# A two-layer language tower on one core: the second softmax's maxima as biases of eight short exponentials with accumulated sums, and the first norm on VectorE

## The chip, the cores and the metric

The kernel runs on 1 core of one Trainium2 chip. The metric is device time in microseconds (us) of one execution. Engines are named PE (TensorE matmul; PEld is its weight load), DVE (VectorE), ACT (ScalarE), POOL (GpSimd) and SP (SyncE, which issues DMAs here).

## The reference, cut to what matters

128 sequences of 128 tokens; every row is gathered from a table (256 columns), goes through a banded attention with 16 heads of 64, and then through a second block with its own attention (16 heads of 16, softmax over the keys of a transposed score matrix), two L2 norms and a gelu.

```python
def _layernorm(x, axis=-1, eps=1e-05):
    m = jnp.mean(x, axis=axis, keepdims=True)
    v = jnp.var(x, axis=axis, keepdims=True)
    return (x - m) / jnp.sqrt(v + eps)
...
    def _L0_ffn_ref(x, Wq, Wk, Wv, Wo, Wff):
...
        q = split_heads(x @ Wq)
        k = split_heads(x @ Wk)
        v = split_heads(x @ Wv)
        scores = jnp.einsum('bqd,bkd->bkq', q, k) / jnp.sqrt(jnp.asarray(D, x.dtype))
        attn = jax.nn.softmax(scores, axis=-1)
        out = jnp.einsum('bkq,bkv->bqv', attn, v)
        z = out.reshape(B, H, S, dh).transpose(0, 2, 1, 3).reshape(B, S, L)
        z = z @ Wo
        z = _l2_normalize(z)
        z = z @ Wff
        z = _l2_normalize(z)
        z = jax.nn.gelu(z, approximate=False)
        return z
    h = _L0_tok_ref(x, L0_tok_weight)
    h = h + _L0_attn_ref(_layernorm(h, axis=-1), ...)
    h = h + _L0_ffn_ref(_layernorm(h, axis=-1), ...)
```

## The kernel before, in words

The sequences go four at a time: 32 groups. One iteration has eight steps, numbered 0 to 7, and is a software pipeline: while a step does one tile of the first attention of a group (`sm`: scores on AB, exponential `e_f`, `pv`, `o`), it also does projections of the next group (`k`, `q`, `v`), and the second block (`wo`, `x2T`, `qk2`, `s2`, `z`, `wf`) of the one before. The table AT gives each job its step; FIRST and SECOND give the order of the jobs in the two halves of a step, one list for even and one for odd steps. Each engine runs its own program in that order, and semaphores tie them together.

Nearly every job leaves a 128x512 result on one of the four banks of `ring` in PSUM. It is taken off in two halves: ACT writes the fp16 rounding (`taken`: k_hi, q_hi, v_hi, oT_hi, ...), and DVE writes what the rounding left (`rest`: k_lo, ...). PE may start a job only when the job before it on the same bank has been taken off (`done`, in `job`). The banks come round about every four jobs. So `wf` of step 3 takes the bank of `qk2` of step 3, `v` of step 4 that of `z` of step 4, `k` of step 0 that of `v` of step 7, and `wo` of step 0 that of `o` of step 7; `wo` of step 6 needs the data of `o` of step 5.

The second softmax handles eight heads per step (`s2`, tile EF of two PSUM banks, one only, called scores2). PE makes the scores (`scores2`), DVE takes the negative row maxima (neg_max2, L769), PE adds them to the scores with two matmuls of 512 columns against the identity, as the last thing of the step (`less_max2`, L966), ACT then takes one exponential over all 1024 columns at the start of the next step (`exp2`, L569), and DVE sums it there (`sums`, L730). Every second step `sums` goes on to the reciprocal and scales v2 by it (v2n, L740).

The first norm of the next group: DVE makes mean and variance in step 1 (`first_norm`), POOL the power -0.5 and four shifts (L429, L432), ACT the four normalised tiles `xn` in step 2 (`normed`, L576: two in the middle, two at the end), which PE transposes in step 3 (`xT`, L840).

Of the kernel before, what the change touches and what calls it, by code (L numbers as in the profile page):

```python
# [8 lines left out]
ALU = mybir.AluOpType  # L9
# [10 lines left out]
def tower_kernel(nc, tok, table, wq, bq, wk, bk, wv, bv, wo, bo, wq2, wk2, wv2, wo2, wff, out):  # L20
# [88 lines left out]
    with ctx:  # L109
# [3 lines left out]
        def sem(name):  # L113
            return ctx.enter_context(nc.semaphore(name))
# [133 lines left out]
        ln1_rs = sem("ln1_rs")  # L248
        ln1_sh = sem("ln1_sh")
        xn_ok = sem("xn_ok")  # L250
# [19 lines left out]
        s2_ps = sem("s2_ps")  # L270
        s2_less = sem("s2_less")
        m2_ok = sem("m2_ok")
        f_exp = sem("f_exp")
        f_sum = sem("f_sum")
        r2_ok = sem("r2_ok")
# [80 lines left out]
        def _(pool):  # L356
# [34 lines left out]
            def iteration(it, live):  # L391
                for s in range(STEPS):
# [93 lines left out]
        def _(act):  # L486
# [85 lines left out]
            def normed(it, d, t):  # L572

                act.wait_ge(ln1_sh, count(it, 1, d, 1))
                ge(act, made["xT"], count(it, T // 2, d, 0))
                nc.scalar.activation(xn[:, t], rows[:, t], ACT.Identity, scale=rstd[:, 0, t:t + 1],  # L576
                                     bias=shift[:, 0, t:t + 1]).then_inc(xn_ok, 1)

            def iteration(it, live):
                for s in range(STEPS):  # L580
                    for d, v in before(s, live, "s2"):
                        exp2(it, d, v)
                    for kind, d, n in jobs(s, live, 0):
                        if kind != "wo":
                            taken(it, kind, d, n)
                    for d, t in before(s, live, "wo"):
# [3 lines left out]
                                             bias=shift[:, 1, t:t + 1]).then_inc(x2_ok, 1)  # L590
                    if s == 2 and -1 in live:
                        normed(it, -1, 0)
                        normed(it, -1, 1)
                    if s == 4 and 2 in live:
# [6 lines left out]
                    for d, w in at("sm", s, live):  # L601
                        act.wait_ge(st_ps, count(it, W, d, w + 1))
                        ge(act, e_l, count(it, W, d, w - 1))
                        nc.scalar.activation(e_f[:, w % 2].rearrange("p b c n -> p b (c n)"), AB[:], ACT.Exp,  # L604
                                             scale=SCALE1).then_inc(e_exp, 1)
                    for kind, d, n in jobs(s, live, 1):
                        if kind != "pv":
                            taken(it, kind, d, n)
                    if s == 2 and -1 in live:
                        normed(it, -1, 2)  # L610
                        normed(it, -1, 3)
                    if (it, s) in SETUP:
# [7 lines left out]
        def _(dve):  # L620
# [94 lines left out]
            def first_norm(it):  # L715
# [9 lines left out]
                nc.vector.tensor_scalar(rstd[:, 0], mv[:, 0, :, 1], LN_EPS, None, ALU.add).then_inc(ln1_eps, 1)  # L725

            def sums(it, d, v):
                t, c = v // 2, v % 2
                dve.wait_ge(f_exp, count(it, 2 * W, d, 2 * v + 2))
                nc.vector.tensor_reduce(out=sum2[:, t % 2, c * 8:(c + 1) * 8], in_=f[:, t % 2, c], op=ALU.add,  # L730
                                        axis=AX.X).then_inc(f_sum, 1)
                if c == 0:
                    return
                dve.wait_ge(f_sum, count(it, W, d, v + 1))
                nc.vector.reciprocal(rsum2[:, t % 2], sum2[:, t % 2]).then_inc(r2_ok, 1)
# [11 lines left out]
            def iteration(it, live):  # L747
                for s in range(STEPS):
# [17 lines left out]
                    for d, v in at("s2", s, live):  # L766
                        dve.wait_ge(s2_ps, count(it, W, d, v + 1))
                        ge(dve, s2_less, count(it, W, d, v - 1))
                        nc.vector.tensor_reduce(out=neg_max2[:, v % 2], in_=EF[:].rearrange("p b (c n) -> p b c n", c=4),  # L769
                                                op=ALU.max, axis=AX.X, negate=True).then_inc(m2_ok, 1)  # L770
                    for kind, d, n in jobs(s, live, 1):
                        if kind != "v2":
                            rest(it, kind, d, n)
                    if SETUP.get((it, s)) == "wv":
                        lows("wv")
# [6 lines left out]
        def _(pe):  # L782
# [163 lines left out]
            def scores2(it, d, v):  # L946

                t, c = v // 2, v % 2
                if c == 0:
                    pe.wait_ge(qk2_in[t % 2], 16 * (2 * (it - d) + t // 2 + 1))  # L950
                if v == 0 and it - d == 0:
                    pe.wait_ge(c_ok, 1)
                    pe.wait_ge(wf_high, 2)
                ge(pe, f_exp, count(it, 2 * W, d, 2 * v))
                for m in range(4):
                    for b in range(2):
                        r = slice(b * HALF, (b + 1) * HALF)
                        ins = MM(EF[:, b, m * P:(m + 1) * P], qk2T[r, t % 2, 1, 4 * c + m], qk2T[r, t % 2, 0, 4 * c + m],  # L958
                                 start=m == 0, stop=False, skip_group_check=True)
                ins.then_inc(s2_ps, 1)  # L960

            def less_max2(it, d, v):

                pe.wait_ge(m2_ok, count(it, W, d, v + 1))
                for b in range(2):
                    ins = MM(EF[:, b], ident_b[:], neg_max2[:, v % 2, b].unsqueeze(2).broadcast_to([P, 4, P]),  # L966
                             start=False, stop=True, skip_group_check=True)
                ins.then_inc(s2_less, 1)

            def iteration(it, live):  # L970
                for s in range(STEPS):
# [22 lines left out]
                    for kind, d, n in jobs(s, live, 1):  # L994
                        job(it, kind, d, n)
                    for d, v in second:
                        less_max2(it, d, v)

# [30 lines left out]
```

## Time and profile before

| | us |
|---|---|
| median of 3 runs (range) | 2989.05 (2988.03 to 2990.57) |
| the profiled execution's own time | 2990.47 |
| its span, first to last instruction | 2988.7 |
| PE busy | 2910.0 (97%) |
| DVE busy | 2335.1 (78%) |
| POOL busy | 1954.6 (65%) |
| ACT busy | 1817.3 (61%) |

Granted TensorE clock, mean over the span: 0.992 of full speed. The time is that of the core; the span leaves out 1.8 us around the program. Busy PE time counts modelled ends, so neighbouring matmuls overlap in it: what a matmul takes from the engine is the distance of its start to the next one's start. The same holds for ACT and DVE, whose next instruction starts before the last one has ended.

### The profile page before, as it was taken

The numbers are of one execution on the slowest core, as the hardware profiler recorded it, in microseconds if no ns is written. First come the engines' busy times: TensorE is split into PE (matmuls) and PEld (weight loads), VectorE is DVE, ScalarE is ACT, GpSimd is POOL, SyncE is SP. The second block draws the span as 40 slices with busy tenths as digits, with TensorE's granted clock in tenths as the row PEclk, the third lists the DMA queues.
The fourth block names the chain that finished last, engine by engine and source line by source line (L and its number), as shares of the span: only waits on it lengthen the run. The fifth ranks groups of instructions, "written<-read, shape, count | busy, mean of one in ns | idle before, by whom it ended". The sixth has DMA issues, their size and how long they took to land. (4 is left out here: it accounts for less than half of the span.)

```text
span 2988.7 us, 90545 instructions
## 1 busy us (share of the span) xinstructions
PE 2910.0 (97%) x37583; PEld 1878.4 (63%) x37583; DVE 2335.1 (78%) x3949; ACT 1817.3 (61%) x3344; POOL 1954.6 (65%) x2137
## 2 busy tenths in 40 slices
PE   7999999999999999999999999999999999999985
PEld 3666666666666666666666666666666666666652
DVE  4777888878888878888878888778788877887774
ACT  4556666566665566665666666666665666665653
POOL 5756666667666666666676666666666666667661
PEclk9999999999999999999999999999999999999997
DMA  2022222222212222212222212222212221222211
GB/s 89 23 44 41 34 46 42 44 48 40 37 41 48 44 45 43 37 37 51 44 44 44 37 37 51 44 44 35 46 37 46 49 44 30 51 37 44 44 39 41
DMA packets 308314, 128.92 MB, mean 43 GB/s; under 512 B 280233, under 2 KB 298946, under 8 KB 307906
## 3 DMA queue, kind: packets, MB, share of 16 engines
q1 hardware_dynamic: 295618, 89.56, 16.1%
q0 software_dynamic: 12288, 33.57, 5.4%
q8 instruction: 299, 4.90, 0.7%
q14 instruction: 109, 0.89, 0.1%
HBM read 39.20 MB, written 16.78 MB: 19 GB/s over the span
## 5 line engine op out<-in xcount | busy, mean ns | idle before, releaser
L412 POOL TENSOR_TENSOR e_lo<-e_f,e_hi 128x1024 f16<-128x1024 f32 x256 | 545.8, 2132 | 22.0
L604 ACT ACTIVATE e_f<-scores 128x1024 f32<-128x1024 f32 x256 | 263.0, 1027 | 283.6 <-PE scores L927 269.9
L791 PE MATMUL ring<-xT_hi,w_hi 128*128 128x512 f16 x1024 | 389.6, 380 | 4.1 <-DVE k_lo L673 1.6
L535 ACT ACTIVATE q_hi<-ring,bias_qk 128x512 f16<-128x512 f32 x256 | 176.1, 688 | 355.7 <-PE ring L791 355.7
L791 PE MATMUL ring<-xT_lo,w_hi 128*128 128x512 f16 x1024 | 389.6, 380 | 0.0
L791 PE MATMUL ring<-xT_hi,w_lo 128*128 128x512 f16 x1024 | 389.6, 380 | 0.0
L398 POOL TENSOR_SCALAR_AFFINE_SELECT e_f<-e_f 128x1024 f32<-128x1024 f32 x256 | 281.8, 1101 | 143.3 <-ACT e_f L604 143.0
L769 DVE TENSOR_REDUCE neg_max<-scores 128x8 bf16<-128x1024 f32 x256 | 312.4, 1220 | 2.3 <-PE scores L958 1.8
L673 DVE SCALAR_TENSOR_TENSOR q_lo<-ring,bias_qk,q_hi 128x512 f16<-128x512 f32 x256 | 191.8, 749 | 155.2 <-ACT q_hi L535 152.8
L730 DVE TENSOR_REDUCE sum<-f 128x8 f32<-128x1024 f32 x256 | 309.3, 1208 | 4.8 <-ACT f L569 4.8
L752 DVE TENSOR_REDUCE neg_max<-scores 128x8 bf16<-128x1024 f32 x256 | 310.7, 1214 | 0.0
L409 POOL CAST e_hi<-e_f 128x1024 f16<-128x1024 f32 x256 | 265.5, 1037 | 51.0 <-POOL e_f L403 51.0
L791 PE MATMUL ring<-wo_hi,oT_hi 128*128 128x256 f16 x1024 | 279.1, 273 | 0.9 <-DVE oT_lo L683 0.9
L791 PE MATMUL ring<-wo_hi,oT_lo 128*128 128x256 f16 x1024 | 279.1, 273 | 0.0
L791 PE MATMUL ring<-wo_lo,oT_hi 128*128 128x256 f16 x1024 | 279.1, 273 | 0.0
L569 ACT ACTIVATE f<-scores 128x1024 f32<-128x1024 f32 x256 | 263.1, 1028 | 10.5 <-issue 5.4
L442 POOL TENSOR_TENSOR rstd<-rstd,pow_half 128x1 f32<-128x1 f32 x128 | 72.0, 563 | 293.9 <-DVE rstd L712 293.9
L535 ACT ACTIVATE k_hi<-ring,bias_qk 128x512 f16<-128x512 f32 x256 | 176.0, 687 | 136.1 <-PE ring L791 136.1
L673 DVE SCALAR_TENSOR_TENSOR k_lo<-ring,bias_qk,k_hi 128x512 f16<-128x512 f32 x256 | 192.1, 750 | 85.1 <-ACT k_hi L535 84.7
L678 DVE TENSOR_TENSOR v_lo<-ring,v_hi 128x512 f16<-128x512 f32 x256 | 177.0, 691 | 102.4 <-ACT v_hi L538 102.4
L538 ACT ACTIVATE v_hi<-ring 128x512 f16<-128x512 f32 x256 | 152.9, 597 | 155.7 <-PE ring L791 155.7
L791 PE MATMUL ring<-v_hi,e_hi 128*128 128x66 f16 x2048 | 216.4, 195 | 3.8 <-issue 2.8
(152 smaller groups left out, 8586.4 us busy)
## 6 DMA issues: line engine op xcount, KB each, us to landing
out_dram<-y SPq DMA_DIRECT2D x32, 512.0 KB, 4.3
rows<-in_L_tok_weight_dram,idx POOLq DMA_INDIRECT x128
res<-in_L_tok_weight_dram,idx POOLq DMA_INDIRECT x128
qk2T<-qk SPq DMA_TRANSPOSE x128, 4.7
idx<-in_x_dram SPq DMA_DIRECT2D x64, 2.0 KB, 3.4
f<-in_L_attn_Wk_dram SPq DMA_DIRECT2D x1, 1024.0 KB, 5.1
f<-in_L_attn_Wq_dram SPq DMA_DIRECT2D x1, 1024.0 KB, 6.4
qk2T<-in_L_attn_Wo_dram SPq DMA_DIRECT2D x1, 1024.0 KB, 9.3
```

The lines of the kernel that those rows point to most:

```text
L398: nc.gpsimd.affine_select(out=ef, in_=ef, compare_op=ALU.is_ge, fill=0.0, base=0, pattern=[[0, 2 * C4], [1, P]], channel_multiplier=-1).th ...
L409: nc.gpsimd.tensor_copy(e_hi[:, w % 2].rearrange("p b c n -> p (b c n)"), e_f[:, w % 2].rearrange("p b c n -> p (b c n)")).then_inc(e_h, 1)
L412: nc.gpsimd.tensor_tensor(e_lo[:, w % 2].rearrange("p b c n -> p (b c n)"), e_f[:, w % 2].rearrange("p b c n -> p (b c n)"), e_hi[:, w % 2 ...
L535: nc.scalar.activation(hi[:, n], b, ACT.Identity, bias=bias_qk[:, w, n:n + 1]).then_inc(high[kind], 1)
L569: nc.scalar.activation(f[:, t % 2, c].rearrange("p (b m) n -> p b (m n)", b=2), EF[:], ACT.Exp, scale=SCALE2).then_inc(f_exp, 2)
L604: nc.scalar.activation(e_f[:, w % 2].rearrange("p b c n -> p b (c n)"), AB[:], ACT.Exp, scale=SCALE1).then_inc(e_exp, 1)
L673: nc.vector.scalar_tensor_tensor(out=lo[:, n], in0=b, scalar=bias_qk[:, w, n:n + 1], in1=hi[:, n], op0=ALU.add, op1=ALU.subtract).then_inc ...
L678: nc.vector.tensor_tensor(v_lo[:, t, hs, 0:HD], b.rearrange("p (h d) -> p h d", d=HD), v_hi[:, t, hs, 0:HD], ALU.subtract).then_inc(done[k ...
L730: nc.vector.tensor_reduce(out=sum2[:, t % 2, c * 8:(c + 1) * 8], in_=f[:, t % 2, c], op=ALU.add, axis=AX.X).then_inc(f_sum, 1)
L752: nc.vector.tensor_reduce(out=neg_max[:, w % 2], in_=AB[:].rearrange("p b (c n) -> p b c n", c=C4), op=ALU.max, axis=AX.X, negate=True).th ...
L769: nc.vector.tensor_reduce(out=neg_max2[:, v % 2], in_=EF[:].rearrange("p b (c n) -> p b c n", c=4), op=ALU.max, axis=AX.X, negate=True).th ...
L791: ins = MM(dst, x, w, start=n == 0, stop=n == 3 * len(a) - 1, skip_group_check=True)
```

## The change

The matmuls that add the maxima are gone. DVE scales neg_max2 (now fp32, eight columns) to bias2 right behind the maximum. ACT takes eight exponentials of 128 columns, each with its own column of bias2 as the bias and with the row sum accumulated into sum2: two behind the step's q_hi, two behind its v_hi, four behind its oT_hi, in the step of the scores and no longer in the next one. DVE's sum is gone. The first norm's four tiles xn go from ACT to DVE, at the end of step 2, as subtract and multiply with mean and rstd; POOL's four shifts are gone.

```diff
-        neg_max2 = sb("neg_max2", [P, 2, 2, 4], BF16)
+        neg_max2 = sb("neg_max2", [P, 8], F32)
+        bias2 = sb("bias2", [P, 8], F32)
...
-                        pool.wait_ge(ln1_rs, count(it, 1, -1, 1))
-                        for t in range(T):
-                            sh = nc.gpsimd.tensor_scalar(shift[:, 0, t:t + 1], mv[:, 0, t, 0:1], rstd[:, 0, t:t + 1],
-                                                         -1.0, ALU.mult, ALU.mult)
-                        sh.then_inc(ln1_sh, 1)
...
-            def exp2(it, d, v):
+            def exp2(it, d, v, some):
 
                 t, c = v // 2, v % 2
-                act.wait_ge(s2_less, count(it, W, d, v + 1))
+                act.wait_ge(m2_ok, count(it, W, d, v + 1))
                 ge(act, made["z"], count(it, T, d, t - 1))
-                nc.scalar.activation(f[:, t % 2, c].rearrange("p (b m) n -> p b (m n)", b=2), EF[:], ACT.Exp,
-                                     scale=SCALE2).then_inc(f_exp, 2)
...
+                ge(act, r2_ok, count(it, T, d, t - 1))
+                for h in some:
+                    ins = nc.scalar.activation(f[:, t % 2, c, h], EF[:, h // 4, h % 4 * P:(h % 4 + 1) * P], ACT.Exp,
+                                               scale=SCALE2, bias=bias2[:, h:h + 1],
+                                               accum_out=sum2[:, t % 2, c * 8 + h:c * 8 + h + 1])
+                ins.then_inc(f_exp, 1)
...
+                    places = {"q": (range(0, 2), range(0, 2)), "v": (range(2, 4), range(2, 4)), "o": (range(4, 8), range(4, 8))}
...
+            def normed(it):
+
+                dve.wait_ge(ln1_rs, count(it, 1, -1, 1))
+                ge(dve, made["xT"], count(it, T // 2, -1, 0))
+                for t in range(T):
+                    nc.vector.tensor_scalar(xn[:, t], rows[:, t], mv[:, 0, t, 0:1], rstd[:, 0, t:t + 1], ALU.subtract,
+                                            ALU.mult).then_inc(xn_ok, 1)
+
             def sums(it, d, v):
                 t, c = v // 2, v % 2
-                dve.wait_ge(f_exp, count(it, 2 * W, d, 2 * v + 2))
-                nc.vector.tensor_reduce(out=sum2[:, t % 2, c * 8:(c + 1) * 8], in_=f[:, t % 2, c], op=ALU.add,
-                                        axis=AX.X).then_inc(f_sum, 1)
...
                         dve.wait_ge(s2_ps, count(it, W, d, v + 1))
-                        ge(dve, s2_less, count(it, W, d, v - 1))
...
+                        dve.wait_ge(m2_raw, count(it, W, d, v + 1))
+                        ge(dve, f_exp, count(it, 3 * W, d, 3 * v))
+                        nc.vector.tensor_scalar(bias2[:], neg_max2[:], SCALE2, None, ALU.mult).then_inc(m2_ok, 1)
...
-                ge(pe, f_exp, count(it, 2 * W, d, 2 * v))
+                ge(pe, f_exp, count(it, 3 * W, d, 3 * v))
...
-            def less_max2(it, d, v):
-
-                pe.wait_ge(m2_ok, count(it, W, d, v + 1))
-                for b in range(2):
-                    ins = MM(EF[:, b], ident_b[:], neg_max2[:, v % 2, b].unsqueeze(2).broadcast_to([P, 4, P]),
-                             start=False, stop=True, skip_group_check=True)
-                ins.then_inc(s2_less, 1)
```

On PE, at the end of a step, the four transposes of `o` were followed by the two matmuls of 512 columns and then by the next step's first matmuls on AB; before:

```order
L791 MATMUL ring<-w1_hi,xT_hi 128x512
L791 MATMUL ring<-w1_lo,xT_hi 128x512
L791 MATMUL ring<-w1_hi,xT_lo 128x512
L869 MATMUL ring<-ident,o_f 128x128 x4
L966 MATMUL scores2<-neg_max2,ident_b 128x512 x2
L914 MATMUL scores1<-ident_h,band 128x4x64 x4
```

The two of L966 are gone and the next step follows the transposes; nothing else on PE changes place.

On ACT, from q_hi of step 3 into step 4, the step that also has the gelu (y<-z2,inv between two table loads); before:

```order
L535 ACTIVATE q_hi<-ring,bias_qk 128x512
L538 ACTIVATE v_hi<-ring 128x8x64
L542 ACTIVATE oT_hi<-ring 128x512
L569 ACTIVATE f<-scores2 128x1024
L526 ACTIVATE x2T_hi<-ring 128x256
L535 ACTIVATE k_hi<-ring,bias_qk 128x512
L599 ACT_TABLE_LOAD
L599 ACTIVATE y<-z2,inv 128x256 x4
L604 ACT_TABLE_LOAD
```

and now, where every row of f is also followed by a read of its accumulated sum:

```order
L529 ACTIVATE q_hi<-ring,bias_qk 128x512
L565 ACTIVATE f,sum2<-scores2,bias2 128x128 x2
L532 ACTIVATE v_hi<-ring 128x8x64
L565 ACTIVATE f,sum2<-scores2,bias2 128x128 x2
L536 ACTIVATE oT_hi<-ring 128x512
L565 ACTIVATE f,sum2<-scores2,bias2 128x128 x4
L520 ACTIVATE x2T_hi<-ring 128x256
L529 ACTIVATE k_hi<-ring,bias_qk 128x512
L585 ACT_TABLE_LOAD
L585 ACTIVATE y<-z2,inv 128x256 x4
```

Four exponentials now stand ahead of oT_hi that were none before, and four instead of one behind it.

On DVE, from oT_lo of step 2 into step 3 (neg_max is the first attention's maximum, qk2 the remainder of the qk2 job); before:

```order
L683 TENSOR_TENSOR oT_lo<-ring,oT_hi 128x512
L752 TENSOR_REDUCE neg_max<-scores1 128x8
L687 TENSOR_TENSOR qk2<-ring,qk2 128x2x16x16
L673 SCALAR_TENSOR_TENSOR k_lo<-ring,bias_qk,k_hi 128x512
L663 TENSOR_TENSOR xT_lo<-ring,xT_hi 128x2x2x128 x2
L730 TENSOR_REDUCE sum2<-f 128x8
L769 TENSOR_REDUCE neg_max2<-scores2 128x8
L693 RECIPROCAL rsum<-ring 128x8
```

and now:

```order
L676 TENSOR_TENSOR oT_lo<-ring,oT_hi 128x512
L725 TENSOR_SCALAR xn<-rows,mv,rstd 128x256 x4
L750 TENSOR_REDUCE neg_max<-scores1 128x8
L680 TENSOR_TENSOR qk2<-ring,qk2 128x2x16x16
L666 SCALAR_TENSOR_TENSOR k_lo<-ring,bias_qk,k_hi 128x512
L656 TENSOR_TENSOR xT_lo<-ring,xT_hi 128x2x2x128 x2
L766 TENSOR_REDUCE neg_max2<-scores2 128x8
L771 TENSOR_SCALAR bias2<-neg_max2 128x8
L686 RECIPROCAL rsum<-ring 128x8
```

The four xn stand ahead of the remainder of qk2, the sum is gone, and bias2 is new behind the second maximum (in all steps).

## Rows read from the trace of the kernel before

**Rows 1.** The page: busy time, share and instructions of each engine.

```profile
PE 2910.0 (97%) x37583; PEld 1878.4 (63%) x37583; DVE 2335.1 (78%) x3949; ACT 1817.3 (61%) x3344; POOL 1954.6 (65%) x2137
```

**Rows 2.** Timeline of PE, end of step 3: start us, length us, what.

```profile
1509.41 0.60 PE L869 MATMUL ring<-ident,o_f 128*128 128x128 f32 x4
...
1510.37 0.39 PE L914 MATMUL scores<-ident_h,band 64*128 64x256 bf16 x4
```

**Rows 3.** Timeline of PE, a step of an early iteration without second attention.

```profile
126.86 0.60 PE L869 MATMUL ring<-ident,o_f 128*128 128x128 f32 x4
127.39 0.39 PE L914 MATMUL scores<-ident_h,band 64*128 64x256 bf16 x4
```

**Rows 4.** Timeline of ACT, step 3: activations with an accumulated sum.

```profile
1504.24 0.38 ACT L560 ACTIVATE square<-ring 128x256 f32<-128x256 f32 x1 [0.51 <-PE ring L791]
1504.52 0.19 ACT L560 ACTIVATION_READ_ACCUMULATOR square<-ring 128x1 f32 x1
1504.62 0.38 ACT L560 ACTIVATE square<-ring 128x256 f32<-128x256 f32 x1
```

**Rows 5.** Timeline of ACT, end of step 3 and start of step 4.

```profile
1508.31 0.69 ACT L535 ACTIVATE q_hi<-ring,bias_qk 128x512 f16<-128x512 f32 x1 [1.28 <-PE ring L791]
1509.61 0.60 ACT L538 ACTIVATE v_hi<-ring 128x512 f16<-128x512 f32 x1 [0.61 <-PE ring L791]
1510.10 0.59 ACT L542 ACTIVATE oT_hi<-ring 128x512 f16<-128x512 f32 x1
...
1512.69 0.69 ACT L535 ACTIVATE k_hi<-ring,bias_qk 128x512 f16<-128x512 f32 x1 [0.81 <-PE ring L791]
```

**Rows 6.** Timeline of DVE, end of step 2 and start of step 3.

```profile
1498.59 0.69 DVE L678 TENSOR_TENSOR v_lo<-ring,v_hi 128x512 f16<-128x512 f32 x1 [0.45 <-ACT v_hi L538]
1499.20 0.68 DVE L683 TENSOR_TENSOR oT_lo<-ring,oT_hi 128x512 f16<-128x512 f32 x1
1499.80 1.21 DVE L752 TENSOR_REDUCE neg_max<-scores 128x8 bf16<-128x1024 f32 x1
1501.94 0.69 DVE L687 TENSOR_TENSOR qk<-ring,qk 128x512 f16<-128x512 f32 x1 [0.93 <-ACT qk L551]
```

**Rows 7.** Timeline of PE, step 3: the first matmul of wf.

```profile
1502.75 0.38 PE L791 MATMUL ring<-wf_hi,zT_hi 128*128 128x512 f16 x1
```

**Rows 8.** Timeline of DVE, step 4: the remainder of z.

```profile
1519.04 0.42 DVE L669 TENSOR_TENSOR zT_lo<-ring,zT_hi 128x256 f16<-128x256 f32 x1 [0.48 <-ACT zT_hi L529]
```

**Rows 9.** Timeline of PE, step 4: the first matmul of v.

```profile
1519.53 0.38 PE L791 MATMUL ring<-w_hi,xT_hi 128*128 128x512 f16 x1
```

**Rows 10.** Timeline of DVE, end of step 7: the remainder of v.

```profile
1464.23 0.69 DVE L678 TENSOR_TENSOR v_lo<-ring,v_hi 128x512 f16<-128x512 f32 x1 [0.45 <-ACT v_hi L538]
```

**Rows 11.** Timeline of PE, step 0: the first matmuls of k and of wo.

```profile
1465.19 0.38 PE L791 MATMUL ring<-xT_hi,w_hi 128*128 128x512 f16 x1
...
1466.48 0.27 PE L791 MATMUL ring<-wo_hi,oT_hi 128*128 128x256 f16 x1
```

**Rows 12.** Timeline of DVE, step 1, with the first norm's statistics.

```profile
1480.52 1.21 DVE L730 TENSOR_REDUCE sum<-f 128x8 f32<-128x1024 f32 x1
1481.65 1.40 DVE L719 BATCH_NORM_STATS2 st<-rows 128x6 f32<-128x256 f32 x4
...
1483.68 1.23 DVE L769 TENSOR_REDUCE neg_max<-scores 128x8 bf16<-128x1024 f32 x1
```

**Rows 13.** Waits, all of the span: who waited for whom, us, times, longest us.

```profile
PE ring L869 <- DVE o_f L695: 15.3, 35, 1.9
```

**Rows 14.** One line's instructions: duration in ns, smallest, median, largest.

```profile
L740 DVE TENSOR_TENSOR v2n<-v,rsum x256: 276/288/836, 163.0 to 2969.8; 128x128 f32<-128x128 f32 x128
```

**Rows 15.** Timeline of POOL around two of these.

```profile
1039.19 2.13 POOL L412 TENSOR_TENSOR e_lo<-e_f,e_hi 128x1024 f16<-128x1024 f32 x1
1041.28 0.73 POOL L439 TENSOR_TENSOR res<-res,c_all 128x256 f32<-128x256 f32 x1
```

**Rows 16.** Timeline of DVE, the same stretch.

```profile
1041.53 0.82 DVE L740 TENSOR_TENSOR v2n<-v,rsum 128x128 f32<-128x128 f32 x2
```

More of the change, by code:

```diff
@@ L248, in tower_kernel @@
         ln1_rs = sem("ln1_rs")
-        ln1_sh = sem("ln1_sh")
         xn_ok = sem("xn_ok")
@@ L562, in taken @@
                     nc.scalar.activation(z2[:, n], b[:, D:2 * D], ACT.Copy).then_inc(done[kind], 1)
-            def exp2(it, d, v):
+            def exp2(it, d, v, some):
                 t, c = v // 2, v % 2
-                act.wait_ge(s2_less, count(it, W, d, v + 1))
+                act.wait_ge(m2_ok, count(it, W, d, v + 1))
                 ge(act, made["z"], count(it, T, d, t - 1))
-                nc.scalar.activation(f[:, t % 2, c].rearrange("p (b m) n -> p b (m n)", b=2), EF[:], ACT.Exp,
-                                     scale=SCALE2).then_inc(f_exp, 2)
[L572 to L577, printed above, removed]
+                ge(act, r2_ok, count(it, T, d, t - 1))
[4 more added lines that the diff above has]
+                ins.then_inc(f_exp, 1)
             def iteration(it, live):
                 for s in range(STEPS):
-                    for d, v in before(s, live, "s2"):
-                        exp2(it, d, v)
                     for kind, d, n in jobs(s, live, 0):
@@ L605, in iteration @@
                                              scale=SCALE1).then_inc(e_exp, 1)
+                    places = {"q": (range(0, 2), range(0, 2)), "v": (range(2, 4), range(2, 4)), "o": (range(4, 8), range(4, 8))}
+                    kinds = [kind for kind, _, _ in jobs(s, live, 1)]
                     for kind, d, n in jobs(s, live, 1):
@@ L608, in iteration @@
                             taken(it, kind, d, n)
-                    if s == 2 and -1 in live:
-                        normed(it, -1, 2)
-                        normed(it, -1, 3)
+                        for dd, v in at("s2", s, live):
+                            if kind in places and places[kind][v % 2]:
+                                exp2(it, dd, v, places[kind][v % 2])
+                    for kind in places:
+                        for d, v in at("s2", s, live):
+                            if kind not in kinds and places[kind][v % 2]:
+                                exp2(it, d, v, places[kind][v % 2])
                     if (it, s) in SETUP:
@@ L767, in iteration @@
                         dve.wait_ge(s2_ps, count(it, W, d, v + 1))
-                        ge(dve, s2_less, count(it, W, d, v - 1))
-                        nc.vector.tensor_reduce(out=neg_max2[:, v % 2], in_=EF[:].rearrange("p b (c n) -> p b c n", c=4),
-                                                op=ALU.max, axis=AX.X, negate=True).then_inc(m2_ok, 1)
+                        nc.vector.tensor_reduce(out=neg_max2[:].rearrange("p (b c) -> p b c", b=2),
+                                                in_=EF[:].rearrange("p b (c n) -> p b c n", c=4),
+                                                op=ALU.max, axis=AX.X, negate=True).then_inc(m2_raw, 1)
+                        dve.wait_ge(m2_raw, count(it, W, d, v + 1))
+                        ge(dve, f_exp, count(it, 3 * W, d, 3 * v))
+                        nc.vector.tensor_scalar(bias2[:], neg_max2[:], SCALE2, None, ALU.mult).then_inc(m2_ok, 1)
                     for kind, d, n in jobs(s, live, 1):
@@ L773, in iteration @@
                             rest(it, kind, d, n)
+                    if s == 2 and -1 in live:
+                        normed(it)
                     if SETUP.get((it, s)) == "wv":
@@ L995, in iteration @@
                         job(it, kind, d, n)
-                    for d, v in second:
-                        less_max2(it, d, v)
             setup()
```

10 lines of the change are left out of this document (3 added, 7 removed).

## The prediction

> **What bounds the kernel now.** I read the page first: PE is busy for 97% of the span and the other engines for 61 to 78% [rows 1]. Modelled ends overlap, so I looked at the timeline of PE next: in a steady step each matmul starts as soon as the one before has taken its columns in, and there is no gap from one step into the next [rows 2]. The view of waits confirms it: the longest recurring wait of PE itself is 15.3 us in 35 places, for o_f, all of it a fraction of a per cent [rows 13]. So PE's queue sets the time, and whatever is taken from it is gained as long as ACT and DVE still hand back the ring's banks in time. Then I read the timelines of ACT and DVE at the places where a bank comes back just before PE wants it. There are few, and the sum below is made there.
>
> **What PE loses.** In a step with the two added matmuls the start of the transposes of o and the start of the next step's first matmul are 0.96 us apart (1509.41 to 1510.37, [rows 2]). In an early iteration, where that step has no second attention, the same two instructions follow each other directly and are 0.53 apart (126.86 to 127.39, [rows 3]). So a step gets 0.43 us shorter. There are eight such steps for each of 32 groups: at most 256 x 0.43 = 110 us.
>
> **What an exponential of 128 columns costs ACT.** No row shows one with a bias column and an accumulated sum, so it is put together. A copy of 512 columns gives way to the next instruction after 0.49 us (1509.61 to 1510.10, [rows 5]), a square of 256 after 0.28 (1504.24 to 1504.52, [rows 4]). 256 columns are 0.21, 128 columns less than 256 are 0.105, so a plain activation of 128 takes 0.175. The bias column adds 0.09: q_hi, which has one, lasts 0.69, v_hi without one 0.60 [rows 5]. The read of the sum takes another 0.10 before the next activation starts (1504.52 to 1504.62, [rows 4]). Together 0.37 us; the bounds are 0.25 (bias and read both hidden) and 0.47 (both counted once more for what the pairing might cost). Eight are 2.96, where one of 1024 took 0.49 + 2 x 0.21 = 0.91. ACT gets 256 x 2.05 = 525 us more and loses 128 tiles xn of about half a microsecond: some 2280 us, 76% of the span. It doesn't become the bound in total; what counts is when it comes to each rounding.
>
> The Trainium skill (ScalarE: Activation LUTs, What ACT_TABLE_LOAD costs) puts an activation with one pointer operand at 280 ns + 0.833 ns a column and lets the next one start 93 ns before its end. With the read of [rows 4] that is an estimate of 0.39 a piece by that page; the sum below would give 13 us less gain with it. On the price of the pointer the trace agrees (0.09, [rows 5]).
>
> **Where ACT and DVE are late now.** Between the starts of q_hi and v_hi lie 1.30 us, q_hi takes 0.58 of them (0.49 + 0.09), and two exponentials take 0.74: v_hi is 0.02 late. oT_hi comes 0.49 + 0.74 behind v_hi and no longer 0.49. Behind oT_hi there are four exponentials, 1.48, for the one of 0.91. So ACT leaves a step 0.02 + 0.74 + 0.57 = 1.33 us later than now, and PE is 0.43 ahead. Most jobs of the next step bear that: k_hi had waited 0.81 [rows 5], the squares of wf 0.51 [rows 4], and the banks behind them are wanted two to four jobs later. Four places don't; times are those of the trace, with the shift of PE at the end.
>
> Step 4 (v takes z's bank). From q_hi 1508.31: v_hi 1509.63, oT_hi 1510.86, four exponentials from 1511.35 to 1512.83, x2T_hi (256 columns, 0.28), k_hi 1513.11. It was 1512.69 [rows 5]: 0.42 late. From there to zT_hi ACT has no idle time (two table loads, four gelus, e_f), so zT_lo ends at 1519.46 + 0.42 [rows 8], and v, which started at 1519.53 right behind it [rows 9], starts 0.42 later than now instead of 0.43 earlier: **+0.42**.
>
> Step 3 (wf takes qk2's bank). v_hi starts 0.63 before v_lo [rows 6], at 1497.96, and 0.02 late; oT_hi 1499.21 to 1499.80, oT_lo from 1499.83, then after 0.60 (the distance of oT_lo and neg_max now, [rows 6]) the four xn from 1500.43. A tile of 256 fp32 columns costs DVE between 0.33 (the statistics of the same tiles, 1.40 for four that overlap, [rows 12]) and half of that, should it pass two columns at a time; I take 0.25, since no row tells which. neg_max then runs from 1501.43 to 1502.64, the remainder of qk2 to 1503.33, and wf starts 0.07 behind it, as v does behind zT_lo in [rows 8, 9]: 1503.40. Now it is 1502.75 [rows 7]: **+0.65**, between +0.3 and +1.0. The old order had 0.12 to spare here (1501.94 + 0.69 against 1502.75).
>
> Step 0 (k takes the bank of v of step 7). v_lo runs from 1464.23 for 0.69 [rows 10]; with 0.02 and 0.07 k can start at 1465.01, and starts at 1465.19 now [rows 11]: **-0.18** instead of -0.43. wo of that step is not later again: oT_lo ends at 1466.15 (v_hi at 1463.62, + 1.23 + 0.59 + 0.03 + 0.68), and wo would follow k at 1466.30.
>
> Step 6 (wo needs oT_lo of step 5). By the same chain oT_lo ends 0.33 before wo starts now (1466.15 against 1466.48, [rows 11]), and 0.07 go to the handover: **-0.26**.
>
> In the four other steps nothing stands in the way: **4 x -0.43 = -1.72**.
>
> **What DVE gains.** Its sum, 1.21 a step, goes. In step 1 this matters: there the sum and the statistics put the second maximum off to 1483.68 [rows 12], o_f behind it is late, and PE waits. With the sum gone the maximum starts 1.13 earlier; that covers the waits of [rows 13]: 15.3 / 32 = **-0.48**. bias2, two waits and an instruction of eight columns, costs DVE some 0.2 a step, out of the 1.1 that the sum gave back. POOL's shifts were read by ACT's xn only and had no one waiting in a steady iteration; nothing for them.
>
> **The sum.** -1.72 + 0.42 + 0.65 - 0.18 - 0.26 - 0.48 = -1.57 us an iteration, 32 iterations: -50 us. From the profiled execution's own 2990.5 that is 2940; the median of the three runs is 1.4 lower, which I leave out.
>
> **The rivals.**
>
> Everything stays hidden: an exponential costs 0.25, since bias and read run under the activation before, and xn 0.17. Then only PE's queue counts: -8 x 0.43 - 0.48 = -3.92, 2865. For it speaks that ACT idles a third of the time; against it [rows 4], where the read does hold the next activation.
>
> Slower by ACT: the gain is lost at one price of the exponential. Each 0.01 more costs 0.02 in step 3, 0.08 in step 4, 0.02 in step 6, and, since q_hi's room is used up, 0.02 more in each of the four places: 0.20. The 1.57 are gone at 0.37 + 0.08 = 0.45, and at 0.50 the kernel is 0.13 x 20 - 1.57 = 1.03 an iteration slower: 3023. Against it: each part of the 0.37 has a row. For it: nothing here shows eight in a row, and the bound of 0.47 lies beyond the point.
>
> Slower by DVE and POOL: a multiplication v2n on DVE, with both inputs in SBUF, lasts 0.29 us, but 0.84 at most [rows 14], and the long ones lie beside an addition on POOL and end after it (1041.28 + 0.73, [rows 15, 16]). DVE was held until POOL was through. If bias2, 0.15 long, is held so behind e_lo (2.13, [rows 15]), o_f comes 2.1 late; that is what the statistics do in step 1 (1481.65 to 1483.68), and it costs 0.48 there. Three such steps in eight eat the gain; four give -1.57 + 4 x 0.48 = +0.35, 3002. Against it: e_lo is the fourth operation behind e_f, and bias2 comes as e_f ends, so what it can meet is the first one.
> The Trainium skill (SBUF — State Buffer, Who interferes with whom) makes this a rule: an fp32 tensor_scalar in SBUF on VectorE may take the port pair that it shares with GpSimd, and whoever comes second waits for the whole instruction. That would include xn and bias2; the trace agrees [rows 14 to 16] for an operation with two inputs, and no row shows one for this form.
>
> No change: losses of another 1.4 to 1.7 an iteration somewhere between these, within 6 us of now.
>
> **How the numbers follow.** The partial gain has 0.55, all hidden 0.14, ACT slower 0.13, DVE and POOL slower 0.06, no change 0.12 with 0.07 inside 0.2% and the rest on both sides. 0.2% is about what a measurement of this kernel can tell from no change. The likeliest case's own range is 2920 to 2970: exponentials of 0.34 to 0.40 (-0.4 to +0.6 an iteration) and xn of 0.17 to 0.33 (-0.3 to +0.3). The range for all, 2890 to 3000, cuts half of the hidden case below and the worse half of the slow ones above. Faster 0.73 (0.55, 0.14 and 0.04 of the fourth), same 0.07, slower 0.20.
>
> **What would show it.** PE: no L966, 0.53 from the transposes to the next step; new waits for the remainder of qk2 in step 3 (about 1.1 us against its queue) and of z in step 4 (about 0.85), small ones at k of step 0 and wo of step 6, none left for o_f. ACT: exponentials 0.37 apart with their reads; ACT busy near 2280. DVE: xn 0.17 to 0.33 apart; bias2 of about 0.15, and no longer beside POOL. The prediction is wrong if exponentials are 0.45 apart or more, if bias2 or xn is held, or if a bank that I hold for free (k of step 4, qk2 of steps 1, 5 and 7) comes late.

## The result, and the profile after

The changed kernel takes 2954.03 us (median of 4, 2953.2 to 2955.05), the one before 2988.54 on the same chip: a ratio of 0.9885, 95% interval 0.9868 to 0.9902, or 34.5 us less. The prediction was 2940. The profiled execution of after took 2953.2, its span is 2951.5. One execution of the kernel of run 10 took 5657 us, with PE's own matmuls nearly twice as long, and is left out of the times below.

The page of after gives the busy time of each engine; [rows 1] is its counterpart:

```profile
PE 2820.3 (96%) x37071; PEld 1829.1 (62%) x37071; DVE 2206.6 (75%) x4077; ACT 2172.2 (74%) x7056; POOL 1925.0 (65%) x2009
```

PE lost its 512 matmuls. ACT went up by 355 us and is still idle for a quarter of the span.

The timeline of PE of after at the end of step 3 (start, length), the counterpart of [rows 2]:

```profile
1484.20 0.60 PE L872 MATMUL ring<-ident,o_f 128*128 128x128 f32 x4
1484.73 0.39 PE L917 MATMUL scores<-ident_h,band 64*128 64x256 bf16 x4
```

The next step now starts 0.53 behind the transposes of o, where it was 0.96. So PE's queue is 0.43 shorter in each of 256 steps, 110 us in all. Some 75 of them were given back. The waits of PE itself in after show where (us in all, times, longest us); only the last had a counterpart before [rows 13]:

```profile
PE ring L794 <- DVE qk L680: 35.3, 31, 4.7
PE ring L794 <- DVE zT_lo L662: 17.9, 32, 1.0
PE ring L872 <- DVE o_f L688: 16.3, 35, 3.3
```

A wait costs the queue a little more than PE's idle time, since undisturbed matmuls overlap: one of 0.38 gives way after 0.21 or 0.22, so 0.16 to 0.17 come on top of each gap below; "against the queue" means the gap with them.

**ACT.** The timeline of ACT of after, the last part of a step 3 and the start of step 4, answers to [rows 4, 5]:

```profile
1483.11 0.69 ACT L529 ACTIVATE q_hi<-ring,bias_qk 128x512 f16<-128x512 f32 x1 [1.28 <-PE ring L794]
1483.69 0.36 ACT L565 ACTIVATE f<-scores,bias 128x128 f32<-128x128 f32 x1
1483.94 0.20 ACT L565 ACTIVATION_READ_ACCUMULATOR f<-scores,bias 128x1 f32 x1
1484.04 0.37 ACT L565 ACTIVATE f<-scores,bias 128x128 f32<-128x128 f32 x1
...
1484.40 0.60 ACT L532 ACTIVATE v_hi<-ring 128x512 f16<-128x512 f32 x1
...
1485.58 0.60 ACT L536 ACTIVATE oT_hi<-ring 128x512 f16<-128x512 f32 x1
1486.06 0.39 ACT L565 ACTIVATE f<-scores,bias 128x128 f32<-128x128 f32 x1
...
1487.42 0.43 ACT L520 ACTIVATE x2T_hi<-ring 128x256 f16<-128x256 f32 x1
```

The four behind oT_hi take 1.36 (1486.06 to 1487.42): 0.34 each, of which the read adds 0.09. The first two fill what was a pause between q_hi and v_hi.

**Step 3.** Timelines of DVE and then PE of after; compare [rows 6, 7]:

```profile
1473.76 0.69 DVE L676 TENSOR_TENSOR oT_lo<-ring,oT_hi 128x512 f16<-128x512 f32 x1 [0.49 <-ACT oT_hi L536]
1474.37 1.38 DVE L725 TENSOR_SCALAR xn<-rows,mv,rstd 128x256 f32<-128x256 f32 x4
1475.66 1.22 DVE L750 TENSOR_REDUCE neg_max<-scores 128x8 bf16<-128x1024 f32 x1
1476.79 0.68 DVE L680 TENSOR_TENSOR qk<-ring,qk 128x512 f16<-128x512 f32 x1
```

```profile
1475.43 1.09 PE L843 MATMUL ring<-ident,xn 128*128 128x128 f32 x8
1477.54 0.39 PE L794 MATMUL ring<-wf_hi,zT_hi 128*128 128x512 f16 x1 [1.01 <-DVE qk L680]
```

Four xn take 1.29 (1474.37 to 1475.66), the maximum and the remainder of qk2 come after them, and wf starts 0.07 behind the remainder: a wait of 1.01, 1.17 against the queue.

**Step 4.** DVE, then PE; compare [rows 8, 9]:

```profile
1494.09 0.42 DVE L662 TENSOR_TENSOR zT_lo<-ring,zT_hi 128x256 f16<-128x256 f32 x1 [1.54 <-ACT zT_hi L523]
```

```profile
1494.57 0.39 PE L794 MATMUL ring<-w_hi,xT_hi 128*128 128x512 f16 x1 [0.51 <-DVE zT_lo L662]
```

0.51 of idle, 0.68 against the queue.

**Step 1.** DVE, POOL, PE; compare [rows 12]:

```profile
1457.74 1.22 DVE L766 TENSOR_REDUCE neg_max<-scores 128x8 f32<-128x1024 f32 x1
1459.00 0.68 DVE L771 TENSOR_SCALAR bias<-neg_max 128x8 f32<-128x8 f32 x1
1459.60 0.20 DVE L686 RECIPROCAL rsum<-ring 128x8 f32<-128x8 f32 x1
1459.90 0.69 DVE L688 TENSOR_TENSOR o_f<-ring,rsum 128x512 f32<-128x512 f32 x1
```

```profile
1458.93 0.71 POOL L433 TENSOR_TENSOR res<-res,c_all 128x256 f32<-128x256 f32 x1
```

```profile
1460.73 0.52 PE L872 MATMUL ring<-ident,o_f 128*128 128x128 f32 x3 [0.16 <-DVE o_f L688]
```

bias2 has eight columns. It takes 0.17 us where POOL does nothing as it starts (101 of 256 cases), and 0.68 here: it is held, that is, it ends only when POOL's addition does, 0.04 behind it. The wait for o_f that was to disappear is still there: 0.16 of idle, 0.33 against the queue. A steady iteration of before had hardly more:

```profile
1576.35 0.63 PE L869 MATMUL ring<-ident,o_f 128*128 128x128 f32 x4 [0.20 <-DVE o_f L695]
```

Of the 35 waits in [rows 13], 26 are of 0.20 or 0.21; five of 1.26 to 1.92 in the last iterations make up 8.0 of the 15.3 us.

**Steps 0 and 6.** PE, the first matmuls of k in step 0 and of wo in step 6, after what stands ahead of them; compare [rows 11]:

```profile
1439.92 0.44 PE L882 MATMUL ring<-ident,x 128*128 128x128 f32 x2
1440.42 0.39 PE L794 MATMUL ring<-xT_hi,w_hi 128*128 128x512 f16 x1
...
1508.65 0.38 PE L794 MATMUL ring<-xT_hi,w_lo 128*128 128x512 f16 x1
1509.07 0.27 PE L794 MATMUL ring<-wo_hi,oT_hi 128*128 128x256 f16 x1
```

k starts 0.06 behind the modelled end of the transposes of x, so 0.22 is lost; wo starts 0.42 behind a matmul that gives way after 0.22, so 0.20.

### The profile page after: what moved, and what is told of

Its sections match the earlier page's. It is cut to its first block and busy times, and to the rows that moved or that the text cites. A ratio compares the mean times of both kernels' runs of the same rounds, so it can differ in the third digit from the quotient of the medians.

```text
span 2951.5 us, 93641 instructions
## 1 busy us (share of the span) xinstructions
PE 2820.3 (96%) x37071; PEld 1829.1 (62%) x37071; DVE 2206.6 (75%) x4077; ACT 2172.2 (74%) x7056; POOL 1925.0 (65%) x2009
## 5 line engine op out<-in xcount | busy, mean ns | idle before, releaser
L565 ACT ACTIVATE f<-scores,bias 128x128 f32<-128x128 f32 x2048 | 728.6, 379 | 3.4 <-DVE bias L771 3.4
L565 ACT ACTIVATION_READ_ACCUMULATOR f<-scores,bias 128x1 f32 x2048 | 452.7, 221 | 0.0
L766 DVE TENSOR_REDUCE neg_max<-scores 128x8 f32<-128x1024 f32 x256 | 312.0, 1219 | 68.7 <-PE scores L961 60.7
L750 DVE TENSOR_REDUCE neg_max<-scores 128x8 bf16<-128x1024 f32 x256 | 311.0, 1215 | 0.0
L676 DVE TENSOR_TENSOR oT_lo<-ring,oT_hi 128x512 f16<-128x512 f32 x256 | 176.9, 691 | 127.1 <-ACT oT_hi L536 127.1
L794 PE MATMUL ring<-v_lo,e_hi 128*128 128x66 f16 x2048 | 215.4, 192 | 0.0
L794 PE MATMUL ring<-v_hi,e_lo 128*128 128x66 f16 x2048 | 214.0, 192 | 0.0
```

The costliest lines, as they stand in the source:

```text
L565: ins = nc.scalar.activation(f[:, t % 2, c, h], EF[:, h // 4, h % 4 * P:(h % 4 + 1) * P], ACT.Exp, scale=SCALE2, bias=bias2[:, h:h + 1], a ...
L676: nc.vector.tensor_tensor(oT_lo[:, t, cs].rearrange("p c n -> p (c n)"), b, oT_hi[:, t, cs].rearrange("p c n -> p (c n)"), ALU.subtract).t ...
L750: nc.vector.tensor_reduce(out=neg_max[:, w % 2], in_=AB[:].rearrange("p b (c n) -> p b c n", c=C4), op=ALU.max, axis=AX.X, negate=True).th ...
L766: nc.vector.tensor_reduce(out=neg_max2[:].rearrange("p (b c) -> p b c", b=2), in_=EF[:].rearrange("p b (c n) -> p b c n", c=4), op=ALU.max ...
L794: ins = MM(dst, x, w, start=n == 0, stop=n == 3 * len(a) - 1, skip_group_check=True)
```

## The experiments

The theory: what the shorter queue should give is lost in these five waits, each by its own chain, 1.17 (step 3), 0.68 (step 4), 0.33 (step 1, where 0.38 was lost before), 0.22 (step 0) and 0.20 (step 6) us an iteration. The rival: ACT's added work paces the kernel as a whole, so that a wait taken away comes back elsewhere. Times are medians; the kernel before had 2988.2 to 2989.0 beside them (2992.5 in one execution beside the second run of number 10).

**1. The norm alone** (e1). Before, with the four xn on DVE at the end of step 2; large exponentials and added matmuls stay.

> Before, with only the first norm moved to VectorE (the large exponentials and the two added matmuls stay). Theory (the time is lost in a few named waits of PE for banks): the four tiles take 1.3 us on VectorE at the end of step 2, so the remainder of qk2 in step 3 ends later by about 0.35 us where the old order had 0.12 to spare; wf of step 3 waits 0.23 more an iteration, 7 us in all: 2996. Rival (ScalarE's total load paces the kernel): four activations of half a microsecond are taken from ScalarE in each iteration, and the time falls, to 2970 to 2985.

3008.7, ratio 1.0064 (1.0050 to 1.0077): slower by 20 us, three times the theory's 7, and the rival is out. DVE and then POOL of this kernel, end of step 2, and the wait of PE:

```profile
1504.80 2.01 DVE L713 TENSOR_SCALAR xn<-rows,mv,rstd 128x256 f32<-128x256 f32 x4
1506.73 1.21 DVE L741 TENSOR_REDUCE neg_max<-scores 128x8 bf16<-128x1024 f32 x1
```

```profile
1503.56 2.13 POOL L411 TENSOR_TENSOR e_lo<-e_f,e_hi 128x1024 f16<-128x1024 f32 x1
```

```profile
PE ring L782 <- DVE qk L668: 22.1, 31, 1.9
```

The four take 1.93 here, not 1.29. The first lies beside POOL's e_lo and ends 0.15 behind it, 1.04 long where the others take 0.40. In after the exponentials push xn back to where e_lo is over. So the norm on DVE costs 0.6 us a group when it is alone, more than half of it by the hold (0.62 for the expected 0.23); the step 3 of after was priced nearly right because xn had moved out of it.

**2. The exponentials alone** (e2). After, with the norm back on ACT and POOL:

```diff
+                    if s == 2 and -1 in live:
+                        normed(it, -1, 0)
+                        normed(it, -1, 1)
...
-                    if s == 2 and -1 in live:
-                        normed(it)
```

> After, with the first norm put back on ScalarE, with GpSimd's shifts. Theory (named waits): ScalarE has two pieces of half a microsecond more in the middle of step 2 and two at its end, so oT_hi of step 2 and with it the remainder of qk2 in step 3 come later than with the norm on VectorE by about 0.3 us net; wf of step 3 waits 1.5 instead of 1.17: 10 us above after, 2964. Rival (the norm's place is what costs, VectorE is the late one): wf of step 3 waits less than 1.0 and the time is 2948 or lower.

2972.1 (0.9941, 0.9928 to 0.9955), 18 above after. The sign is the theory's, the place is not. PE's waits of this kernel:

```profile
PE ring L803 <- DVE qk L699: 34.5, 31, 4.7
PE ring L803 <- DVE zT_lo L681: 29.6, 61, 1.0
PE ring L852 <- ACT xn L580: 10.9, 30, 4.6
```

wf's wait for qk2 is as long as in after; v of step 2 waits for zT_lo as well now, behind a bias2 of 0.91, and the transposes wait for the last xn. The recurring wait for o_f in step 1 is gone (six are left, 10.4 us). DVE and POOL there:

```profile
1563.51 0.17 DVE L782 TENSOR_SCALAR bias<-neg_max 128x8 f32<-128x8 f32 x1
1564.50 0.74 POOL L439 TENSOR_TENSOR res<-res,c_all 128x256 f32<-128x256 f32 x1
```

POOL's four shifts stand ahead of its addition again, so the addition begins 0.99 behind bias2's start and holds nothing. Moving the norm is worth 18 us once the exponentials are short, and costs 20 without them.

**3. z first** (e4). After, with zT_hi of step 4 ahead of the table's second load:

```diff
                         ins.then_inc(gelu_ok, 1)
+                        for kind, d, n in jobs(s, live, 1):
+                            if kind == "z":
+                                taken(it, kind, d, n)
```

> After, with z's upper half of step 4 taken on ScalarE ahead of the second load of the table and of e_f. Theory (named waits): z is made some 1.8 us before it is taken, so zT_lo comes early enough, v of step 4 no longer waits (0.68 us an iteration, 22 us): 2932. Rival (ScalarE's load as a whole paces the kernel): the 0.68 comes back at the next wait for a bank, 2950 to 2954.

2953.8: no change (after 2954.0), the rival's number. The trace shows what took it. DVE, POOL and PE of this kernel in step 6:

```profile
1514.40 0.93 DVE L774 TENSOR_SCALAR bias<-neg_max 128x8 f32<-128x8 f32 x1
1515.25 0.41 DVE L665 TENSOR_TENSOR zT_lo<-ring,zT_hi 128x256 f16<-128x256 f32 x1
```

```profile
1514.21 1.10 POOL L397 TENSOR_SCALAR_AFFINE_SELECT e_f<-e_f 128x1024 f32<-128x1024 f32 x1
```

```profile
1515.72 0.39 PE L797 MATMUL ring<-w_hi,xT_hi 128*128 128x512 f16 x1 [0.46 <-DVE zT_lo L665]
```

Step 4 has no wait left; v of step 6 now waits for its own z, which stands behind a bias2 that ends with POOL's operation. That is not ACT's load but a second chain, and run 7 tests it.

**4. wf's bank ahead of xT's** (e5).

```diff
-    FIRST = [["x2T", "k", "wo"], ["qk2", "k", "xT", "wf"]]
+    FIRST = [["x2T", "k", "wo"], ["qk2", "k", "wf", "xT"]]
```

> After, with wf put ahead of xT in the list that gives out the banks of step 3, so that the last of xT's banks and not wf's waits for the remainder of qk2. Theory (named waits): the last xT comes about 0.8 us later in PE's queue than wf's first matmul, so a wait of about 0.4 is left of 1.17: 0.78 an iteration, 25 us, 2929. Rival (ScalarE's load as a whole paces the kernel): the time comes back elsewhere, 2950 to 2954.

2926.4 (0.9790, 0.9776 to 0.9803), 27.6 below after, against the theory's 25 and the rival's 0 to 4. The wait for qk is down from 35.3 us:

```profile
PE ring L843 <- DVE qk L680: 7.6, 30, 1.7
```

**5. The base with a plain copy** (p0). All further kernels have the transposition of qk2 by DMA replaced by a plain copy, so the scores of the second attention are not the reference's; none of runs 6 to 11 was made with the transposition.

```diff
-                        sp.dma_start_transpose(qk2T[:, t % 2].rearrange("p w h n -> p (w h) n"),
+                        sp.dma_start(qk2T[:, t % 2].rearrange("p w h n -> p (w h n)"),
```

> After, with the transposition of qk2 by DMA replaced by a plain copy of the same 512 KB by one DMA on the same queue; the scores of the second attention are therefore not the reference's, in this run and in those that are built on it. It is the base for those. Theory and rival alike: nobody waits for this transfer in a steady iteration, so the time is that of after, 2950 to 2958; if the copy lands later than the 4.4 us of the transposition and after PE wants it, the scores wait for it and the base is slower.

2955.6 (0.9887, 0.9872 to 0.9902), with the waits of after. It stands for after below.

**6. bias2 read partly from PSUM** (p6).

```diff
-                        nc.vector.tensor_scalar(bias2[:], neg_max2[:], SCALE2, None, ALU.mult).then_inc(m2_ok, 1)
+                        nc.vector.scalar_tensor_tensor(out=bias2[:], in0=neg_max2[:], scalar=SCALE2, in1=EF[:, 0, 0:8],
+                                                       op0=ALU.mult, op1=ALU.bypass).then_inc(m2_ok, 1)
```

> The base with the plain copy, and bias2 (eight columns) made by an operation that has one of its two inputs in PSUM, where it had its input and output in SBUF alone. Theory (GpSimd's addition holds bias2 in step 1, and o_f behind it is late): bias2 takes about 0.17 us everywhere and o_f comes 0.5 earlier in step 1, the wait of 0.33 us an iteration is gone, 10 us below the base: 2944 if the base is at 2954. Rival (o_f is late in step 1 because the statistics and the lower half of k are, not by the hold): within 2 us of the base, with o_f's wait as before.

2942.4 (0.9846, 0.9833 to 0.9860), 13 below the base. The group of bias2 in after and, below it, here (total us, mean ns):

```profile
L771 DVE TENSOR_SCALAR bias<-neg_max 128x8 f32<-128x8 f32 x256 | 114.4, 447 | 8.7
```

```profile
L771 DVE SCALAR_TENSOR_TENSOR bias<-neg_max,scores 128x8 f32<-128x8 f32 x256 | 41.4, 162 | 8.7
```

The longest of the 256 is 0.165 us, beside whatever POOL does, and the recurring wait for o_f is gone: 6 of 35 are left. The Trainium skill (SBUF — State Buffer, Who interferes with whom) says that an operation of VectorE with at most one input in SBUF, outside its two-port modes, does not contend with GpSimd; this agrees.

**7. z first and bias2 together** (p10).

> The base with the plain copy, z's upper half of step 4 taken ahead of the table's load, and bias2 read partly from PSUM. The former alone moved v's wait from step 4 to step 6, where bias2 ends with GpSimd's multiplication and the lower half of z waits behind it. Theory (that hold is all that keeps the gain of 0.65 an iteration back): both waits for z are gone and o_f's of step 1 too, 0.65 + 0.33 an iteration, 31 us below the base: 2923 if the base is at 2954. Rival (ScalarE's load as a whole paces the kernel): no more than the part for step 1, 10 us below the base.

2925.3 (0.9785, 0.9772 to 0.9798), 30 below the base. The first alone gave 0, the second 13. So what kept the first from paying was the hold in step 6.

**8. All exponentials behind oT_hi** (p7).

```diff
-                    places = {"q": (range(0, 2), range(0, 2)), "v": (range(2, 4), range(2, 4)), "o": (range(4, 8), range(4, 8))}
+                    places = {"o": (range(0, 8), range(0, 8))}
```

> The base with the plain copy, and all eight exponentials of a step behind oT_hi, none behind q_hi and v_hi. Theory (named waits): oT_hi and oT_lo come 0.6 to 0.7 us earlier, so wf of step 3 waits 0.66 less for the remainder of qk2 and wo of step 6 no longer waits for oT_lo (0.20); 0.86 an iteration, 27 us below the base: 2927 if the base is at 2954. Rival (ScalarE's total load paces the kernel): ScalarE leaves each step as late as before, 0 to 4 us below the base.

3021.8 (1.0112, 1.0096 to 1.0127): 66 above the base, and neither side had it. ACT of this kernel from step 0 into step 1:

```profile
1480.24 0.69 ACT L529 ACTIVATE q_hi<-ring,bias_qk 128x512 f16<-128x512 f32 x1 [1.73 <-PE ring L794]
1481.53 0.60 ACT L532 ACTIVATE v_hi<-ring 128x512 f16<-128x512 f32 x1 [0.61 <-PE ring L794]
...
1485.24 0.65 ACT L543 ACTIVATE qk<-ring 128x512 f16<-128x512 f32 x1
```

The pause of 0.61 ahead of v_hi stays empty. From q_hi to the next step's first work ACT needs 5.00 us; in after it is 4.31 (1483.11 to 1487.42). PE's waits for zT_lo rise from 18.1 us in the base to 56.6, those for o_f from 15.7 to 37.4. I had counted what oT_hi wins and forgotten what the pause held. ACT 0.69 later in every step costs 2.07 an iteration, and the kernel is slower than before.

**9. Three changes together** (p11): z first, bias2 by PSUM, wf's bank.

> The base with the plain copy (scores of the second attention not the reference's), z's upper half of step 4 ahead of the table's load, bias2 read partly from PSUM, and wf's bank ahead of xT's in step 3. Theory (named waits, each lost by itself): the 30 us that the first two gave together and the 28 us of the third add up, 58 below the base of 2956: 2898. Rival (with two waits gone a common bound shows, ScalarE or PE's queue): they add up to less than 45, above 2911.

2898.0 (0.9695, 0.9682 to 0.9708), 57.6 below the base: they add up, as the theory of separate waits has it.

**10. Two and six** (p12), on top of these three.

```diff
+                    places = {"q": (range(0, 2), range(0, 2)), "o": (range(2, 8), range(2, 8))}
```

> The kernel with the three changes (plain copy, scores of the second attention not the reference's), and the exponentials in two groups, two behind q_hi and six behind oT_hi, none behind v_hi. Putting all eight behind oT_hi left the pause between q_hi and v_hi unused, ScalarE left each step 0.7 us later, and the time rose by 66 us; here that pause stays used. Theory: oT_hi comes 0.68 and oT_lo 0.54 earlier, ScalarE leaves the step as before; the waits left for oT_lo at wo of step 6 (0.20) and for qk2's remainder at xT of step 3 (0.25) go: 14 us below the kernel with the three changes, 2884 if that is at 2898. Rival (the order within the step does not matter as long as ScalarE leaves it at the same time): within 3 us of it.

2886.6 (0.9656, 0.9643 to 0.9669), 11 below run 9. Run once more for its waits:

> The kernel with the three changes and the exponentials in groups of two and six once more (plain copy, scores of the second attention not the reference's), for its waits. Theory: at 2886 no wait of PE recurs for oT_lo at wo of step 6, and at most 0.1 us in each iteration for qk2's remainder at xT of step 3; k's wait for v_lo in step 0 stays at 0.22. Rival (the 11 us came from elsewhere): those waits stand as in the kernel with the three changes, 0.20 and 0.21 twice.

2886.0. The longest waits of PE in it, by their sum:

```profile
PE ring L901 <- DVE v2n L741: 14.1, 34, 5.4
PE scores L965 <- ACT f L565: 11.9, 7, 4.3
```

No row for qk recurs: step 3 lasts 11.21 us, in run 9 it was 11.64, and that is the whole gain. wo of step 6 no longer waits (it starts 2.12 us into the step, where it was 2.32), but a later matmul of that step now waits for v2n, mostly 0.15 of idle (34 waits, where run 9 had 8), and step 6 lasts 11.21 as in run 9 (11.20). k's wait in step 0 stands (0.23).

**11. Without the accumulated sum** (p13). The sums are a constant 1, so the weights are not normalised.

```diff
-                                               scale=SCALE2, bias=bias2[:, h:h + 1],
-                                               accum_out=sum2[:, t % 2, c * 8 + h:c * 8 + h + 1])
+                                               scale=SCALE2, bias=bias2[:, h:h + 1])
```

> The base with the plain copy, and the exponentials without the accumulated sum (the sums are a constant 1, set once, so the second attention's weights are not normalised); it takes the read of the sum away, 0.09 us of the 0.34 of each exponential. The prediction's rule (each 0.01 of the exponential's price is worth 0.20 us an iteration in the sum over all places) would give 0.09 x 20 = 1.8 an iteration, 58 us, 2898. The theory of named waits: the wait of step 3 shrinks by 2 x 0.09 only, that of step 4 by up to 0.55, which step 6 gives back at bias2 and z, step 1 stays, step 6's wo gains up to 0.2: 0.4 an iteration, 13 us, 2943, and the rule holds for prices that rise, not for one that falls.

2909.5 (0.9735, 0.9721 to 0.9748), 46 below the base: 1.44 an iteration over all 32, 1.28 in a steady one (88.91 to 87.63 us), nearer to the rule's 1.8 than to the 0.4 of my chain. The exponentials, and PE's first two waits:

```profile
1478.73 1.17 ACT L565 ACTIVATE f<-scores,bias 128x128 f32<-128x128 f32 x4
1479.73 0.65 ACT L543 ACTIVATE qk<-ring 128x512 f16<-128x512 f32 x1
```

```profile
PE ring L794 <- DVE qk L679: 30.5, 31, 4.0
PE ring L872 <- DVE o_f L687: 10.8, 6, 2.8
```

Four in 1.00, so 0.25 each. Step 3, with wf's wait, got 0.18 shorter, as expected, but z's wait in step 4 went from 18.1 us to 2.9 (the step got 0.55 shorter) and o_f's left step 1, though bias2 is held there for 0.68 as before. I had let step 6 and step 1 stand; both begin with work of ACT (e_f ahead of POOL's operation, k_hi ahead of the statistics), and came earlier with it (step 1 by 0.36, step 6 by 0.18).

## Why the prediction was right, and where a term failed

**PE's queue.** 0.43 a step, as predicted; eight steps make 3.44 an iteration. Of these the forecast gave back 1.87, and 2.22 were given back; 2954 lies in the likeliest case's own 2920 to 2970.

**The price of the exponential.** 0.37 was predicted, 0.34 measured: 0.25 with its bias, as run 11 shows, and 0.09 for the read, which does hold the next one back. So "all hidden" is out by that run; its price of 0.25 exists only without the sum.

**Step by step** (predicted and measured, us an iteration; measured is the wait against the queue less 0.43):

| | predicted | measured |
|---|---|---|
| four plain steps | -1.72 | -1.72 |
| step 4, v behind z | +0.42 | +0.25 |
| step 3, wf behind qk2 | +0.65 | +0.74 |
| step 0, k behind v | -0.18 | -0.21 |
| step 6, wo behind oT_lo | -0.26 | -0.23 |
| step 1, o_f | -0.48 | -0.05 (0.33 less 0.38) |
| sum | -1.57 | -1.22 |

The lengths of the steps can be read directly: from the first matmul of scores (L914 before, L917 after) to that of the next step, medians of 23 steady iterations.

| step | 0 | 1 | 2 | 3 | 4 | 5 | 6 | 7 | all |
|---|---|---|---|---|---|---|---|---|---|
| before | 11.42 | 11.17 | 11.52 | 11.64 | 11.42 | 10.77 | 11.42 | 10.77 | 90.13 |
| after | 11.22 | 10.69 | 10.99 | 12.45 | 11.68 | 10.34 | 11.19 | 10.34 | 88.90 |

So a steady iteration is 1.23 shorter. 32 times that is 39 us; the spans differ by 37.2 (2988.7 less 2951.5), and the rest is start and end: up to the 25th step 283.8 us where it was 292.6, from the 225th on 445.1 where it was 442.3. Four of the five places were named with their waits; step 4 is smaller because the exponential is cheaper, step 3 larger because an xn takes 0.32 and not 0.25 (argued from these two prices; no run isolates them). Step 2 gained 0.10 more than PE's queue gave; run 1, in which ACT makes no xn either, has the same 0.10 there.

**The term that failed is "with the sum gone the maximum starts 1.13 earlier; that covers the waits" in step 1**: -0.48 was forecast and -0.05 came, 0.43 an iteration or 14 us, as much as is missing from 2940 (the other errors nearly cancel, which is luck). First, it was mis-sized: 15.3 / 32 spreads the long waits of the last iterations over all, and [rows 12] are of an iteration with a wait of 0.56; a steady iteration had 0.38 to give. Second, the wait wasn't covered, for two reasons. The maximum starts 7.14 us after the step's first matmul, where it was 7.90: 0.76 earlier and not 1.13, since k_lo and the statistics behind it start 0.38 later, as ACT leaves the step before later. And bias2 is held by POOL's addition for 0.68. It took both: run 6 took the hold away and run 11 part of the lateness, and in each the wait was gone. Run 2 shows where the hold comes from: there bias2 starts as late, but POOL's shifts keep the addition behind it. So "nothing for them", said of the shifts, failed too: the change took them away and so brought the addition beside bias2.

**bias2 is held after all**, which the prediction named as a sign of being wrong. It expected bias2 "of about 0.15, and no longer beside POOL". In steps 2 and 6 the first of POOL's operations behind e_f is all that it meets, as written, but that one lasts 1.10; in step 1 it meets the addition. The hold occurs in three steps of eight: 1, 2 and 6, with 0.68, 1.03 and 1.03 as medians. In after it costs PE in step 1 only; in steps 2 and 6 it lay beneath other waits and came out in runs 2 and 3. xn is held in run 1 only, apart from two early tiles in after. So the rival on DVE and POOL had the mechanism and not the size.

**ACT as the bound.** That rival's price list (0.20 an iteration for each 0.01 of an exponential) is right to about a third. Run 11 made each cheaper by 0.09: 1.28 in a steady iteration, 1.44 over all, for the list's 1.8. Run 8 made ACT leave each step 0.69 later, as eight exponentials would that cost 0.086 more: 2.07 for the list's 1.7; its order differs too, so it is no clean test of the list. With the list, the 1.22 measured at 0.34 would be gone at 0.40, an estimate, and not at 0.45; a price between was not run.

## What to carry to other kernels

When an engine's queue gets shorter, list the places where a buffer comes back just before it is wanted, and price each by its own chain: here the five waits accounted for the lost gain to within some us, and removing three of them added up. Read the size of a recurring wait from a steady iteration and not from the total over the number of iterations: start and end can hold half of it. Work that you take off an engine lets what stood behind it come earlier, beside something else. A wait that disappears shows the next one beneath it, so a fix that gives nothing may be half of one: find where the wait went. Put small pieces of added work into pauses that an engine already has; the same eight pieces in another order cost 66 us, and in a third gained 11.

## What the runs showed of the hardware

An operation of eight columns on DVE, 0.17 us alone, took 0.68 beside POOL's addition of 256 columns and up to 1.03 beside its affine select, ending within some 0.04 us of POOL's end (after); with one input in PSUM it took 0.16 beside the same operations (run 6). Beside POOL's power of one column, already running, it took 0.17 (28 cases in after), so not every operation of POOL holds it. An fp32 tile of 128x256 with two column scalars took 0.32 from start to start on DVE, as much as a tile of the statistics (1.39 for four that overlap), and 1.04 when held (run 1). Reading out an accumulated sum kept the next exponential of ACT back by 0.09 (0.34 from start to start in after, 0.25 in run 11).
